# Two chunks per turn of the main loop, features without their padding columns, and no branches around q's sum

## The chip, the cores and the metric

The kernel runs on one core of one Trainium2 chip. The metric is the device time of one execution in microseconds, from the first to the last instruction on that core. TensorE multiplies matrices into PSUM, VectorE and ScalarE work on 128 partitions of SBUF, GpSimd does small arithmetic, and SyncE's queue issues the transfers.

## The reference

The input x has 8 images of 32 channels of 512 x 512. Two layers follow each other.

```
x = x + blur5x5(group_norm(x))                      # separable Gauss, reflected border
x = x + adder_conv3x3(quantise(group_norm(x)), w)   # 32 -> 32 channels, pad 1

quantise(v): integers q = round(clip(v * 128, -127, 127)), and the weights likewise
adder_conv:  out[f] = -sum over c, kh, kw of |q[c, i + kh, j + kw] - qw[f, c, kh, kw]|, times 1/128
```

## The kernel before

**The second layer** is the bulk. |a - b| is written as 2 max(a, b) - a - b, or as 2 relu(a - b) - a + b. For each output channel f and each of 9 taps a *feature* is made: max(q, w) by VectorE (`feat_d`, line 852) or relu(q - w) by ScalarE (`feat_a`, line 672), with w a value per partition. A partition is one input channel of one of four bands of 128 rows. A *chunk* is 16 rows of each band, so an image has 8 chunks and the kernel 64. A chunk has 32 x 9 = 288 features, in 8 units of 4 channels (36 features each).

**Layout.** q lies in HBM with one column of padding at each side, so its rows are QP = 514 wide. `xt` holds two chunks' worth of q (slots 0 and 1, by the parity of the chunk), each 18 rows of 514 in one run of bf16. A feature for tap (kh, kw) is made from 16 x 514 = 8224 elements in one run, which starts at row kh. The column shift kw is not in the feature: the matmuls that read it start kw elements further on (`sum_feature`, line 991). So a feature has 8224 columns of which the matmuls read 16 x 512. There are 4 slots for VectorE's features and 2 for ScalarE's.

**Summing.** TensorE sums over the input channels with 16 matmuls of 512 columns for each feature (four run side by side on 32 columns of the array), into `sums`. The sum of q itself, which both forms need, is added up once for each chunk, one chunk ahead: `sum_s`, 16 matmuls for each of the 9 taps (line 941), in the second half of the chunk at the steps in S_STEPS (106 to 138 of 144). Which slot of `xt` it reads depends on the parity of the chunk, and before the change two branches select it.

**The order** on each engine is written out by hand. `PREP_MAKERS` and `LATE_MAKERS` give for each feature the engine that makes it (D or A). TensorE sums the features in exactly that order, waits for each, and its last matmul on one frees the slot. A maker waits for a free slot (`feat_d_free`, `feat_a_free`).

**Preparation.** The first layer and the quantising of two channels (a group g) run in between: 18 groups ahead of the loop, then two groups within each of the first 55 chunks (`PREP_CHUNKS`): float32 blur matmuls at 48 steps (lines 908, 912), evictions (550), moments of the group on ScalarE (579, 584, 597), their means through TensorE (889, 890), VectorE's copies of them (lines 753 to 760) and the coefficients on GpSimd (498), the quantising (604) and the clipping (771). The last nine chunks have none of this, and make 219 features on VectorE and 69 on ScalarE in place of 224 and 64.

**Loops.** Each engine has its own counted loops: one for the chunks with preparation, one or two for the rest. In the loop the chunk's number k is a register, and so are the addresses into `xt` and the values waited for. The last unit's end of a chunk is done in the next chunk, under `If(k)` in the chunks with preparation.

## Time and profile before

| | |
|---|---|
| time, median of 3 runs | 33721.99 us (33687.02 to 33763.88) |
| the profiled execution's own time | 33743.52 us |
| its span | 33741.7 us |
| VectorE busy | 33076.8 us (98%) |
| ScalarE busy | 32565.7 us (97%) |
| TensorE matmuls busy | 27322.9 us (81%) |
| granted TensorE clock, mean | 0.945 of full speed |

The profile shows one execution. For a group of instructions its rows give the line, the engine, the operation, output<-inputs, the shape (partitions x elements for each partition), the count, then the busy time in us and the mean duration of one in ns, and last the idle time just ahead of them with what ended it. "PEld" is TensorE's loading of weights, "DVE" VectorE, "ACT" ScalarE, "POOL" GpSimd; "PEq" is TensorE's own sequencer.

### The profile page before, as it was taken

How to read it: one execution, taken by the hardware profiler on the slowest of the kernel's cores; microseconds unless marked ns; L12 is line 12 of the kernel's file. 1: busy time of each engine (PE TensorE's matmuls, PEld its weight loads, DVE VectorE, ACT ScalarE, POOL GpSimd, SP SyncE). 2: the span in 40 equal slices, each digit the busy share in tenths (PEclk: the TensorE clock that was granted, in tenths of full speed). 3: DMA queues.
4: the chain of work that ended last, by engine and by line, in shares of the span. 5: the costliest groups of instructions: out<-in, count | busy, mean ns of one | idle time of the engine just before them, and what ended most of it. 6: DMA issues, size and time to landing. Idle time of an engine off the chain costs nothing.

```text
span 33741.7 us, 745266 instructions
## 1 busy us (share of the span) xinstructions
PE 27322.9 (81%) x319724; PEld 9858.5 (29%) x320300; DVE 33076.8 (98%) x15360; ACT 32565.7 (97%) x7918; POOL 3035.5 (9%) x1161
## 2 busy tenths in 40 slices
PE   8888888888888888888888888888888888766666
PEld 2222222222222222222322222223222222222222
DVE  5999999999999999999999999999999999999999
ACT  5999999999999999999999999999999999999999
POOL 2110000101000011011000000100010001000000
PEclk8999999999999999999999999999999999999899
DMA  4111111111111111111111111111111111111110
GB/s 134 40 45 47 40 43 44 45 43 40 49 43 41 43 46 43 42 40 49 43 40 43 46 43 43 40 49 43 40 45 44 43 43 40 43 23 22 23 25 17
DMA packets 706863, 1447.61 MB, mean 43 GB/s; under 512 B 152852, under 2 KB 284436, under 8 KB 695376
## 3 DMA queue, kind: packets, MB, share of 16 engines
q1 hardware_dynamic: 703568, 1398.62, 16.4%
q8 instruction: 2685, 43.99, 0.6%
q14 instruction: 610, 5.00, 0.1%
HBM read 694.31 MB, written 672.14 MB: 40 GB/s over the span
## 4 chain that ended last, share of the span: by engine, by line
DVE 43%; issue 39%; PE 10%; ACT 6%; POOL 2%; DVEq 0%; ACTq 0%; DMA 0%; SPq 0%; POOLq 0%; PEld 0%
DVE feat_d L852 42%; ACT feat_a L672 6%; PE sums L991 6%; PE blurred L908 2%; POOL coef L498 1%; POOL spread L498 1%; PE blurred L912 1%; PE sums L927 0%; PE sums L928 0%; ACT res L609 0%; PE sums L934 0%; DVE q_int L771 0%; DVEq L851 0%; PE sums L1002 0%; PE blurred L927 0%
## 5 line engine op out<-in xcount | busy, mean ns | idle before, releaser
L852 DVE TENSOR_SCALAR feat_d<-xt,qw 128x8224 bf16 x14291 | 32527.3, 2354 | 244.6 <-PE sums L991 239.9
L672 ACT ACTIVATE feat_a<-xt,neg_qw 128x8224 bf16 (+1 forms) x4141 | 29365.1, 7155 | 701.4 <-PE sums L991 690.4
L991 PE MATMUL sums<-feat_d,sel 128*32 128x512 bf16 x228656 | 15600.7, 402 | 3842.0 <-DVE feat_d L852 3735.0
L991 PEld LDWEIGHTS sums<-feat_d,sel 128*32 128x32 bf16 x228656 | 5479.6, 100 | 14610.6 <-DVE feat_d L852 8574.3
L991 PE MATMUL sums<-feat_a,sel 128*32 128x512 bf16 x66256 | 4804.7, 414 | 1971.5 <-ACT feat_a L672 1967.5
L908 PE MATMUL blurred<-xin,kept 128*128 128x512 f32 x7040 | 3952.1, 643 | 0.0
L991 PEld LDWEIGHTS sums<-feat_a,sel 128*32 128x32 bf16 x66256 | 1658.2, 102 | 5002.2 <-ACT feat_a L672 2653.7
L498 POOL TENSOR_TENSOR spread<-x_stats,moment 128x1 f32<-128x1 f32 x257 | 779.1, 3031 | 24431.5 <-DVE moment L754 19893.4
L908 PEld LDWEIGHTS blurred<-xin,kept 128*128 128x128 f32 x7040 | 1062.3, 188 | 1523.4 <-issue 1486.9
L498 POOL TENSOR_TENSOR coef<-moment,neg_half 128x1 f32<-128x1 f32 x257 | 1259.6, 4901 | 1626.0 <-DVE moment L756 841.3
L912 PE MATMUL blurred<-halo,kept 20*128 20x512 f32 x1760 | 1022.4, 661 | 0.0
L908 PE MATMUL blurred<-xin,centre 128*128 128x512 f32 x1760 | 990.4, 645 | 0.0
L1002 PE MATMUL sums<-res,kept 128*128 128x512 f32 x2048 | 973.3, 598 | 0.0
L550 ACT ACTIVATE xin<-blurred,coef 128x512 f32<-128x512 f32 (+1 forms) x660 | 602.6, 913 | 77.3 <-PE blurred L912 77.3
L941 PE MATMUL blurred<-xt,sel 128*32 128x512 bf16 x9216 | 631.4, 395 | 0.9 <-DMA xt<-q_scratch 0.9
L609 ACT ACTIVATE res<-sums,bias 128x1024 f32<-128x1024 f32 x512 | 564.6, 1103 | 4.1 <-PE sums L1002 4.0
L498 POOL TENSOR_TENSOR coef<-moment,coef 128x1 f32<-128x1 f32 x386 | 558.3, 1446 | 68.9 <-POOL coef L498 68.7
L1002 PEld LDWEIGHTS sums<-res,kept 128*128 128x128 f32 x2048 | 394.5, 193 | 326.0 <-issue 253.1
L604 ACT ACTIVATE q_int<-xin,coef 128x4096 int16<-128x4096 f32 x120 | 457.0, 3809 | 12.5 <-POOL coef L498 12.5
L498 POOL TENSOR_TENSOR spread<-spread 128x1 f32<-128x1 f32 x257 | 438.5, 1706 | 46.1 <-POOL spread L498 46.1
L597 ACT ACTIVATE q_int<-xin,x_stats 128x4096 bf16<-128x4096 f32 x110 | 410.3, 3730 | 3.6
L584 ACT ACTIVATE q_int<-xin,x_stats 128x4096 bf16<-128x4096 f32 x110 | 409.4, 3722 | 1.8
(115 smaller groups left out, 4252.0 us busy)
## 6 DMA issues: line engine op xcount, KB each, us to landing
res<-x_scratch SPq DMA_DIRECT2D x4096, 64.0 KB, 2.1
out<-res SPq DMA_DIRECT2D x4096, 64.0 KB, 1.9
xin<-x SPq DMA_DIRECT2D x122, 2048.0 KB, 9.4
x_scratch<-xin SPq DMA_DIRECT2D x120, 2048.0 KB, 7.5
xt<-q_scratch SPq DMA_DIRECT2D x256, 578.2 KB, 9.4
q_scratch<-q_int SPq DMA_DIRECT2D x256, 514.0 KB, 8.9
halo<-xin SPq DMA_DIRECT2D x2310, 12.0 KB
xt<-x SPq DMA_DIRECT2D x8, 2048.0 KB, 9.4
```

The source lines that it names most:

```text
L498: return lambda: nc.gpsimd.tensor_tensor(o, a, b, op)
L550: nc.scalar.activation(rows_of[p][:, first:end, 2:2 + W], blurred[:, bank:bank + end - first, :], ACT.Identity, bias=coef1[:, p % 2, 1:2], ...
L597: nc.scalar.activation(junk(g), rows_of[p][:, :, 2:2 + W], ACT.Square, bias=x1_stats[:, 0:1], accum_out=x1_stats[:, 1:2]).then_inc(x1_seen, 1)
L604: nc.scalar.activation(q_int[:, :, 2:2 + W], rows_of[p][:, :, 2:2 + W], ACT.Identity, bias=coef2[:, 1:2], scale=coef2[:, 0:1]).then_inc(q_ ...
L609: nc.scalar.activation(res[:, u % 2, :], sums[:, u % 2, :], ACT.Identity, bias=bias[:, int(late), u:u + 1]).then_inc(sums_free, 1)
L672: nc.scalar.activation(feat_a[:, slot, :], xt[:, bass.ds(source + (tap // 3) * QP, FEAT)], ACT.Relu, bias=neg_qw[:, (u * FU + f) * TAPS + ...
L852: nc.vector.tensor_scalar(feat_d[:, slot, :], xt[:, bass.ds(source + (tap // 3) * QP, FEAT)], qw[:, (u * FU + f) * TAPS + tap:(u * FU + f) ...
L908: nc.tensor.matmul(dst, m, rows_of[p][:, i, s:s + W], start=(s == 0), stop=False)
L912: nc.tensor.matmul(dst, halo_m, halo[:, band, :], start=False, stop=True).then_inc(tile_blurred, 1)
L941: ins = nc.tensor.matmul(blurred[32 * j:32 * j + 32, r, :], sel[:, s * (FU + 1) + FU, :], xt[:, at:at + W], start=(tap == 0 and s == 0), s ...
L991: ins = nc.tensor.matmul(sums[32 * j:32 * j + 32, u % 2, r * W:(r + 1) * W], sel[:, s * (FU + 1) + f, :], feat[:, slot, at:at + W], start= ...
L1002: ins = nc.tensor.matmul(sums[:, u % 2, r * W:(r + 1) * W], ident, res[:, u % 2, r * W:(r + 1) * W], start=False, stop=True)
```

## The change

It has three parts.

1. **Features of 16 rows of 512.** The feature is made from 16 rows of 512 elements with a step of 514 between rows, starting at row kh and column kw of `xt`, and is written as one run of 8192. The matmuls then start at a multiple of 512 for every tap. This holds in all 64 chunks. The slots of `feat_d` and `feat_a` shrink from 8224 to 8192 columns.
2. **Two chunks in the loop's body.** On ScalarE, VectorE and TensorE the loop over the 55 chunks with preparation becomes a loop of 27 turns with two chunks each, and one chunk of its own behind it, in which k is the constant 54. In the body the slot of `xt` is fixed by the place of the chunk, so it is no register any more. `If(k)` is left in the first place of the body only. `begun_early(g)` takes over from the test for an integer, since a group number is now a constant in chunk 54 too. SyncE and GpSimd keep their loops.
3. **No branches around q's sum** in the chunks with preparation: `sum_s` for the slot that the place gives stands there alone. The last nine chunks keep the two branches.

```diff
+def begun_early(g):
+
+    return isinstance(g, int) and g <= AHEAD
...
-        feat_d = sb("feat_d", [P, D_SLOTS, FEAT], BF16)
-        feat_a = sb("feat_a", [P, A_SLOTS, FEAT], BF16)
+        feat_d = sb("feat_d", [P, D_SLOTS, ROWS * W], BF16)
+        feat_a = sb("feat_a", [P, A_SLOTS, ROWS * W], BF16)
...
+        def taken(source, tap):
+
+            kh, kw = tap // 3, tap % 3
+            return xt[:, bass.ds(source + kh * QP, FEAT)].rearrange("p (r c) -> p r c", c=QP)[:, :, kw:kw + W]
+
+        def feature(feat, slot):
+            return feat[:, slot, :].rearrange("p (r c) -> p r c", c=W)
 
...
                 act.wait_ge(x1_ready, 8 * g + 8)
-                parts = PAIRS if isinstance(g, int) else X1_PARTS
...
-            def iteration(k, prep, first):
+            def iteration(k, prep, first, parity=None, pair=None):
                 pattern = early if prep else late
-                source = act.snap((k % 2) * XT)
+                source = act.snap((k % 2) * XT) if parity is None else parity * XT
...
-                        nc.scalar.activation(feat_a[:, slot, :], xt[:, bass.ds(source + (tap // 3) * QP, FEAT)], ACT.Relu,
+                        nc.scalar.activation(feature(feat_a, slot), taken(source, tap), ACT.Relu,
...
+                        elif prep and pair is not None:
+                            with act.If(pair):
+                                evict_unit(UNITS * k - 1, UNITS - 1, False)
                         elif prep:
-                            with act.If(k):
-                                evict_unit(UNITS * k - 1, UNITS - 1, False)
+                            evict_unit(UNITS * k - 1, UNITS - 1, False)
...
-            chunks(0, PREP_CHUNKS, True, False)
+            with nc.Fori(0, PREP_CHUNKS // 2, engines=(mybir.EngineType.Activation,), hint_back_edge=True) as pair:
+                for parity in range(2):
+                    k = act.snap(2 * pair + parity)
+                    act.wait_ge(xt_loaded, 64 * k + 64)
+                    iteration(k, True, False, parity, None if parity else pair)
...
-            def iteration(k, prep):
+            def iteration(k, prep, parity=None):
                 pattern = early if prep else late
-                source = dve.snap((k % 2) * XT)
+                source = dve.snap((k % 2) * XT) if parity is None else parity * XT
...
-                        nc.vector.tensor_scalar(feat_d[:, slot, :], xt[:, bass.ds(source + (tap // 3) * QP, FEAT)],
+                        nc.vector.tensor_scalar(feature(feat_d, slot), taken(source, tap),
...
-            chunks(0, PREP_CHUNKS, True)
+            with nc.Fori(0, PREP_CHUNKS // 2, engines=(mybir.EngineType.DVE,), hint_back_edge=True) as pair:
+                for parity in range(2):
+                    k = dve.snap(2 * pair + parity)
+                    dve.wait_ge(xt_loaded, 64 * k + 64)
+                    iteration(k, True, parity)
...
-                kw = tap % 3
                 for s in range(SETS):
                     for r in range(RPB):
                         for j in range(QUAD):
-                            at = ((SETS * j + s) * RPB + r) * QP + kw
+                            at = ((SETS * j + s) * RPB + r) * W
...
-            def iteration(k, prep, last):
+            def iteration(k, prep, last, place=None, pair=None):
                 pattern = early if prep else late
-                parity = pe.snap(k % 2)
+                parity = pe.snap(k % 2) if place is None else None
...
+                        elif prep and pair is not None:
+                            with pe.If(pair):
+                                finish_unit(UNITS * k - 1, k - 1, UNITS - 1)
                         elif prep:
-                            with pe.If(k):
-                                finish_unit(UNITS * k - 1, k - 1, UNITS - 1)
+                            finish_unit(UNITS * k - 1, k - 1, UNITS - 1)
...
-                        with pe.If(parity):
-                            sum_s(0, at_tap, at_tap == TAPS - 1)
-                        with pe.If(1 - parity):
-                            sum_s(1, at_tap, at_tap == TAPS - 1)
+                        if place is not None:
+                            sum_s(1 - place, at_tap, at_tap == TAPS - 1)
+                        else:
+                            with pe.If(parity):
+                                sum_s(0, at_tap, at_tap == TAPS - 1)
+                            with pe.If(1 - parity):
+                                sum_s(1, at_tap, at_tap == TAPS - 1)
...
-            chunks(0, PREP_CHUNKS, True, False)
+            with nc.Fori(0, PREP_CHUNKS // 2, engines=(mybir.EngineType.PE,), hint_back_edge=True) as pair:
+                for place in range(2):
+                    k = pe.snap(2 * pair + place)
+                    pe.wait_ge(xt_loaded, 64 * k + 64)
+                    iteration(k, True, False, place, None if place else pair)
```

On **TensorE**, in the second half of a chunk with preparation, at a step of q's sum that is not the first. `L991` are the matmuls of a feature, `L941` those of q's sum, of which only one of the two groups runs. Before:

```order
L991 MATMUL sums<-feat_d,sel 32x512 x15
L1049 COMPARE_AND_BRANCH
L941 MATMUL blurred<-xt,sel 32x512 x16
L1049 UNCONDITIONAL_BRANCH
L1051 COMPARE_AND_BRANCH
L941 MATMUL blurred<-xt,sel 32x512 x16
L1051 UNCONDITIONAL_BRANCH
L1027 REGISTER_ALU
L991 MATMUL sums<-feat_d,sel 32x512 [waits feat_d_ready]
```

The same place in the changed kernel, where line 1015 sums a feature and line 966 is q's sum:

```order
L1051 REGISTER_ALU
L1015 MATMUL sums<-feat_d,sel 32x512 [waits feat_d_ready]
L1015 MATMUL sums<-feat_d,sel 32x512 x15
L966 MATMUL blurred<-xt,sel 32x512 x16
L1051 REGISTER_ALU
```

The four branch instructions and the group that was jumped over are gone; the matmuls that run are the same.

On **VectorE**, at the end of a chunk with preparation and the start of the next. Before, where line 859 is the loop:

```order
L851 REGISTER_ALU
L852 TENSOR_SCALAR feat_d<-xt,qw 128x8224 [waits feat_d_free]
L851 REGISTER_ALU
L852 TENSOR_SCALAR feat_d<-xt,qw 128x8224 [waits feat_d_free]
L859 REGISTER_ALU
L859 COMPARE_AND_BRANCH
L859 UNCONDITIONAL_BRANCH
```

In the changed kernel, between the two chunks of the body, where line 872 makes a feature:

```order
L872 TENSOR_SCALAR feat_d<-xt,qw 128x8192 [waits feat_d_free]
L886 ISA
L871 ISA [waits xt_loaded]
L872 TENSOR_SCALAR feat_d<-xt,qw 128x8192 [waits feat_d_free]
L871 REGISTER_ALU
L872 TENSOR_SCALAR feat_d<-xt,qw 128x8192 [waits feat_d_free]
```

No branch stands there, and the feature has 32 elements less; the number and order of the features are the same.

## Rows read from the trace of the kernel before

**Rows 1.** The page: busy time of each engine, and the span in 40 slices.
```profile
PE 27322.9 (81%) x319724; PEld 9858.5 (29%) x320300; DVE 33076.8 (98%) x15360; ACT 32565.7 (97%) x7918; POOL 3035.5 (9%) x1161
...
PE   8888888888888888888888888888888888766666
...
DVE  5999999999999999999999999999999999999999
ACT  5999999999999999999999999999999999999999
```

**Rows 2.** Busy time by stretch: chunks with preparation, then the last nine chunks.
```profile
723.70:29238.40 28514.70, 23676.50 (x275486) 8443.64 (x275972) 28223.91 (x13090) 27714.49 (x6819) 2848.45 (x990) 0.95 0.17 43
29238.40:33729.40 4491.00, 3054.66 (x42993) 1206.70 (x43074) 4478.81 (x1972) 4465.38 (x711) 0.00 (x0) 0.91 0.11 23
```

**Rows 3.** Groups of instructions by line and shape: making and summing features.
```profile
L852 DVE TENSOR_SCALAR feat_d<-xt,qw 128x8224 bf16 x14291 | 32527.3, 2354 | 244.6 <-PE sums L991 239.9 <-PEq L982 2.8
L672 ACT ACTIVATE feat_a<-xt,neg_qw 128x8224 bf16 x4072 | 28877.7, 7155 | 696.9 <-PE sums L991 690.4 <-PEq L983 4.2
L991 PE MATMUL sums<-feat_d,sel 128*32 128x512 bf16 x228656 | 15600.7, 402 | 3842.0 <-DVE feat_d L852 3735.0 <-issue 16.9
L991 PE MATMUL sums<-feat_a,sel 128*32 128x512 bf16 x66256 | 4804.7, 414 | 1971.5 <-ACT feat_a L672 1967.5
```

**Rows 4.** Timeline of VectorE, a stretch of nine features with no wait.
```profile
5998.25 20.52 DVE L852 TENSOR_SCALAR feat_d<-xt,qw 128x8224 bf16 x9
```

**Rows 5.** Waits of VectorE: line, for whom, us in total, times, longest.
```profile
DVE feat_d L852 <- PE sums L991: 239.9, 200, 5.1
DVE moment L756 <- PE scal L890: 143.5, 29, 10.1
DVE moment L760 <- PE scal L890: 107.9, 33, 10.3
```

**Rows 6.** VectorE's other groups by shape, those near the feature's form.
```profile
L771 DVE TENSOR_SCALAR q_int<-q_int 128x4096 bf16<-128x4096 int16 x128 | 156.0, 1219 | 15.2 <-ACT q_int L604 15.2
L735 DVE TENSOR_SCALAR qw<-qw,small 128x288 f32<-128x288 f32 x1 | 0.4, 370 | 0.0
L736 DVE TENSOR_SCALAR qw<-qw 128x288 f32<-128x288 f32 x1 | 0.3, 310 | 0.0
L801 DVE SCALAR_TENSOR_TENSOR feat_d<-feat_d 128x2048 f32<-128x2048 f32 x36 | 82.3, 2286 | 0.6
L793 DVE TENSOR_TENSOR feat_d<-xin 128x2048 f32<-128x2048 f32 x20 | 45.8, 2290 | 2.4 <-DVE feat_d L801 2.4
```

**Rows 7.** The line that makes VectorE's features: durations in ns, min/median/max.
```profile
L852 DVE TENSOR_SCALAR feat_d<-xt,qw x14291: 2337/2353/2397, 723.7 to 33727.0; 128x8224 bf16 x199
```

**Rows 8.** ScalarE's groups by shape: sums over a tile, and the eviction of x1.
```profile
L597 ACT ACTIVATE q_int<-xin,x_stats 128x4096 bf16<-128x4096 f32 x110 | 410.3, 3730 | 3.6
L550 ACT ACTIVATE xin<-blurred,coef 128x512 f32<-128x512 f32 x440 | 339.4, 771 | 77.3 <-PE blurred L912 77.3
L550 ACT ACTIVATE xin<-blurred,coef 128x1024 f32<-128x1024 f32 x220 | 263.2, 1196 | 0.0
```

**Rows 9.** Matmul durations in ns, min/median/max: q's sum, then the features' sum.
```profile
L941 PE MATMUL blurred<-xt,sel x9216: 376/379/634, 715.5 to 33224.8; 128*32 128x512 bf16 x197
...
L991 PE MATMUL sums<-feat_d,sel x228656: 376/383/635, 726.1 to 33730.1; 128*32 128x512 bf16 x200
```

**Rows 10.** Timeline from 11.0613 ms, all engines, around one step of q's sum.
```profile
11061.32 1.41 PEld L991 LDWEIGHTS sums<-feat_d,sel 128*32 128x32 bf16 x28 [0.19 <-issue]
11062.84 0.76 PEld L941 LDWEIGHTS blurred<-xt,sel 128*32 128x32 bf16 x16
11063.06 1.04 PE L941 MATMUL blurred<-xt,sel 128*32 128x512 bf16 x16
11063.72 0.76 PEld L991 LDWEIGHTS sums<-feat_d,sel 128*32 128x32 bf16 x16
11063.93 1.04 PE L991 MATMUL sums<-feat_d,sel 128*32 128x512 bf16 x16
```

**Rows 11.** Timeline from 11.043 ms: a place where VectorE waits for TensorE.
```profile
11043.90 0.36 PEld L991 LDWEIGHTS sums<-feat_a,sel 128*32 128x32 bf16 x12 [4.08 <-ACT feat_a L672]
11043.91 1.69 PE L991 MATMUL sums<-feat_a,sel 128*32 128x512 bf16 x16 [3.59 <-ACT feat_a L672]
...
11045.37 3.88 PE L991 MATMUL sums<-feat_d,sel 128*32 128x512 bf16 x48
...
11047.35 9.17 DVE L852 TENSOR_SCALAR feat_d<-xt,qw 128x8224 bf16 x4 [1.73 <-PE sums L991]
```

More of the change, by code:

```diff
@@ L541, in junk @@
             def junk(g):
-                return early_junk if isinstance(g, int) else q_out[:, :, 2:2 + W]
+                return early_junk if begun_early(g) else q_out[:, :, 2:2 + W]
             def x1_tiles(g, p, n):
@@ L572, in x_sum @@
                     act.wait_ge(x_loaded, 16 * (g - AHEAD) + 16)
-                if not isinstance(g, int):
+                if not begun_early(g):
                     act.wait_ge(q_stored, 32 * (g - 1))
@@ L582, in x_square @@
             def x_square(g, p):
-                act.wait_ge(act_step, 1 if isinstance(g, int) and g == 0 else 2 * g)
+                act.wait_ge(act_step, 1 if begun_early(g) and g == 0 else 2 * g)
                 nc.scalar.activation(junk(g), rows_of[p][:, :, 2:2 + W], ACT.Square, bias=x_stats[:, 0:1],
@@ L588, in x1_square @@
                 act.wait_ge(x1_ready, 8 * g + 8)
-                parts = PAIRS if isinstance(g, int) else X1_PARTS
+                parts = PAIRS if begun_early(g) else X1_PARTS
                 nc.scalar.activation(x1_junk[:, 0:parts], x1_part[:, 0:parts], ACT.Identity, scale=-1.0 / GROUP_N,
@@ L592, in x1_square @@
                 act.wait_ge(act_step, 2 * g + 3)
-                if isinstance(g, int):
+                if begun_early(g):
                     act.wait_ge(x_seen, g + 2)
@@ L601, in quantise @@
                 act.wait_ge(coefs2_ready, g + 1)
-                if isinstance(g, int) and g:
+                if begun_early(g) and g:
                     act.wait_ge(q_stored, 32 * g)
@@ L693, in chunks @@
                     iteration(k, prep, first)
-            chunks(0, PREP_CHUNKS, True, False)
+            with nc.Fori(0, PREP_CHUNKS // 2, engines=(mybir.EngineType.Activation,), hint_back_edge=True) as pair:
[3 more added lines that the diff above has]
+                    iteration(k, True, False, parity, None if parity else pair)
+            chunks(PREP_CHUNKS - 1, PREP_CHUNKS, True, False)
             chunks(PREP_CHUNKS, PREP_CHUNKS + 1, False, True)
@@ L861, in chunks @@
                     iteration(k, prep)
-            chunks(0, PREP_CHUNKS, True)
+            with nc.Fori(0, PREP_CHUNKS // 2, engines=(mybir.EngineType.DVE,), hint_back_edge=True) as pair:
[3 more added lines that the diff above has]
+                    iteration(k, True, parity)
+            chunks(PREP_CHUNKS - 1, PREP_CHUNKS, True)
             chunks(PREP_CHUNKS, N_CHUNKS, False)
@@ L1059, in chunks @@
                     iteration(k, prep, last)
-            chunks(0, PREP_CHUNKS, True, False)
+            with nc.Fori(0, PREP_CHUNKS // 2, engines=(mybir.EngineType.PE,), hint_back_edge=True) as pair:
[3 more added lines that the diff above has]
+                    iteration(k, True, False, place, None if place else pair)
+            chunks(PREP_CHUNKS - 1, PREP_CHUNKS, True, False)
             chunks(PREP_CHUNKS, N_CHUNKS - 1, False, False)
```

## The prediction

> **What bounds the kernel now.** I read the page first, for the engine that is never idle. VectorE is busy in nine tenths or more of every slice but the first, and so is ScalarE; TensorE has room [rows 1]. The busy time by stretch then splits the span into its two regimes. The 55 chunks with preparation take 28514.7 us and the last nine 4491.0 [rows 2]. The groups by line say what VectorE does: 14291 features (55 x 224 + 9 x 219) of 2354 ns, and 4141 on ScalarE of 7155 ns (4072 in the row, 69 in a form of their own) [rows 3].
>
> A mean duration is not yet a cost, since neighbours can overlap. The timeline of a stretch without waits shows nine features in 20.52 us [rows 4]. The last takes 2.35, so the eight before it were (20.52 - 2.35) / 8 = 2.271 us apart, 0.08 less than each one lasts. At this spacing the features alone need 12320 x 2.271 = 27979 us of the 28515, which is 98.1%, and 1971 x 2.271 = 4476 of the last 4491, which is 99.7%. So VectorE's features set the time in both stretches. What is left over with preparation is some 536 us. The waits name most of it: 239.9 us before features, all for TensorE to free a slot, and 143.5 and 107.9 us before two copies of a mean [rows 5]; the rest is clipping and small operations.
>
> ScalarE is close behind: 697 us of waiting for slots in the whole kernel, some 11 us a chunk [rows 3]. TensorE waits for VectorE 3735 us and for ScalarE 1968 us in its matmuls of features [rows 3]. That is the cover for anything that it gains or loses.
>
> **The change part by part.**
>
> *Shorter features on VectorE.* Each loses 32 of 8224 elements. The rate comes from two rows of the same operation on 16-bit data: the clip takes 1219 ns for 4096 elements, the feature 2354 for 8224 [rows 3, 6]. The feature has its weight as a value per partition and the clip has constants. The pair of lines 735 and 736, alike but for that, prices it at 370 - 310 = 60 ns [rows 6]. So (2354 - 60 - 1219) / (8224 - 4096) = 0.2604 ns an element, and 32 elements are 8.3 ns. For 14291 features this is 14291 x 8.33 = **119 us** (102.6 with preparation, 16.4 in the last nine chunks). It lies on the path wherever VectorE goes from feature to feature without a wait.
>
> *Breaks between rows.* The old source was one run, the new one is 16 rows. The clip reads and writes 8 rows of 512 out of 516. Its duration less 4096 elements at 0.2604 is 152 ns. The nearest run without breaks is line 801, with 2286 ns for 2048 float32; line 793, which reads rows of 512, has 2290 [rows 6]. So four breaks in each source cost 0 to 4 ns, 1 ns a break at most, and the clip, whose 152 ns has room for no more than a few ns of breaks beside the start of an instruction, points to none. My value is 0. The other end is 16 x 1 = 16 ns a feature, +229 us, which would more than eat the gain. I take the end near 0 because the clip is the same operation in the same data type, and keep the half of the gain (60 us) as the range's inner part for it.
>
> *An odd start.* For kw = 1 the source starts at an odd element, that is 2 bytes past a multiple of 4. Counted from the maker lists, 4727 of VectorE's features are of this kind (and 1417 of ScalarE's). Before, VectorE only ever started at an even one. No row shows VectorE doing so on 16-bit data. What rows show is that the start within a row is indifferent in steps of one row (1028 bytes): all 14291 features, over the three rows kh, lie between 2337 and 2397 ns [rows 7]. TensorE does read from odd starts: q's sum always with kw, at a median of 379 ns beside 383 for the features [rows 9]. The low end is 0. The high end is that VectorE passes half as many elements in a cycle: 8192 x 0.2604 = 2133 ns more for each of the 4727. I take 0, and say so as my choice, not as something shown; the high end is a rival below.
>
> This is where the Trainium skill speaks against the change. "Advanced Engine Details and Errata", section VectorE Performance Modes (2x-1p Requirements), asks for a start address aligned to 4 bytes, and by it the kw = 1 features would run at half the rate. "Vector Engine (DVE) Microarchitecture Reference", section 5.1, reports for the chip that 4-byte alignment made no difference. No run here shows which holds.
>
> *Shorter features on ScalarE.* From the feature and a tile's sum of squares, (7155 - 3730) / 4128 = 0.830 ns an element, so 32 are 26.6 ns [rows 3, 8]. The eviction of x1 has the same slope from one row to two, (1196 - 771) / 512 = 0.830 with a break more, so breaks are free there [rows 8]. A chunk with preparation sheds 64 x 26.6 = 1.70 us on ScalarE and 224 x 8.33 = 1.87 on VectorE. ScalarE falls behind by 0.17 us a chunk, against 11 us that it waits. It adds nothing to the sum, and takes nothing.
>
> *No branches around q's sum: 0.* The timeline at such a step, with TensorE in full flow, has weights of a feature to 11062.73, then q's sum at 11062.84 to 11063.60, then the next feature at 11063.72 [rows 10]. The step to the next group is 0.11 and 0.12 us across the branches, and the 16 matmuls of each group take the same 1.04 us. Nothing is lost at the branches, and TensorE has the waits named above in any case. The rule that speaks for a gain is in "Runtime: NRT & Kernel Launch", section Instruction fetch mechanics: a taken branch can leave what has been fetched and stall. If that held here, TensorE's late frees would be among VectorE's waits, and the price is that of the second rival. The 0.11 us above goes against it.
>
> *Two chunks in the body, a fixed slot: 0.* VectorE's idle time before features is 244.6 us, of which 239.9 is for slots and one piece of 2.8 for TensorE's own sequencer [rows 3]. So 64 starts of a chunk, each behind a jump back, cost VectorE nothing that shows. With half as many jumps there is nothing to win; a body twice as long adds one more passage into new code, about that one 2.8 us at most. That addresses come from a constant and not a register cannot help, since features already overlap by 0.08 us [rows 4].
>
> *What the waits give back.* One wait is drawn out in the timeline: TensorE idles 3.59 us for a feature of ScalarE's, runs the next 16 matmuls in 1.69 us and 48 more in 3.88 (they take 1.04 per 16 elsewhere), and VectorE, with its four slots full, waits 1.73 us [rows 10, 11]. Such a wait is timed by ScalarE's 7.155 us, which shrinks by 0.027, while VectorE would have made three features and shed 0.025 to 0.03 at the same time, and TensorE's share does not shrink at all. So at each of the 200 waits before features and 62 before those two copies [rows 5] some 0.03 us of VectorE's gain is lost: 262 x 0.03 = **8 us**.
>
> **Sum.** 119 - 8 = 111 us less. The profiled execution took 33743.5, so its like would take 33632.5. It lies 21.5 us above the median, well inside the spread of the runs, so against the median the forecast is 33722 - 111 = **33611 us**, 0.33% less. A difference under 0.2% (67 us) can hardly be told from no change in this kernel, whose three runs spread over 77 us.
>
> **The rivals.**
>
> 1. *The rows eat the gain.* A break costs 0.5 ns or so, or an odd start one cycle in each row. 16 x 0.5 = 8 ns cancels the 8.3. The time stays at 33722, give or take 40. For it: the 4 ns between lines 801 and 793. Against it: the clip's 152 ns [rows 6].
> 2. *Waits vanish with the branches.* If TensorE frees slots late because of its branches, VectorE's 239.9 us of waiting [rows 5] would go in part or whole: 33611 - 240 = 33371 at the far end, half of it 33491. Against it: the flow across the branches [rows 10], and the wait drawn out in rows 11, which begins with ScalarE and not with a branch.
> 3. *Slower: odd starts run at half rate.* 4727 x 2133 ns = 10083 us on the path, 33611 + 10083 = 43694. In between any fixed price p for each odd start counts 4727 times; the change is slower from p = 111 / 4.727 = 23 ns on. For it: no row has such a start on VectorE. Against it: the steady duration over starts that differ by 1028 bytes [rows 7], and TensorE's indifference [rows 9], though neither is this engine at this offset.
>
> **How the numbers follow.** I give the forecast 0.64, rival 1 0.12, rival 2 0.11, rival 3 0.13 (0.08 of it at half rate, 0.05 at less). Of the forecast's share 0.02 falls within 0.2%, where breaks take half of the gain and the runs add to it. Faster: 0.64 - 0.02 + 0.11 = 0.73. Same: 0.12 + 0.02 = 0.14. Slower: 0.13. The range goes from 33500, where about half of rival 2's waits have gone, to 33730, which holds rival 1. It leaves out rival 3 and half of rival 2, a little under 0.2. The forecast's own range is 33560 to 33670: the breaks at half the gain above, and the spread of runs at either side.
>
> **What the profile after would show.** VectorE's features of 128x8192 at 2345 or 2346 ns, with little more between least and most than before; a least and most far apart would be rival 3, and an unmoved mean rival 1. ScalarE's at 7128. Features still 0.08 us closer than they last. VectorE's waits before features near 240 us; under 120 would be rival 2. The stretch of 55 chunks shorter by some 95 us and the last nine by 16, so the gain must be there too, where no branch was taken away. I would be wrong if the odd start has a price, if breaks do, or if shifted timing lets TensorE's slower stretches meet VectorE's full slots more often than 200 times.

## The result

The changed kernel takes 33586.5 us (median of 6 runs, 33532.9 to 33622.8), the kernel before 33730.2 in the same job (6 runs, 33687.0 to 33763.9). The ratio is 0.9958, with a 95% interval of 0.9946 to 0.9970: 101 to 182 us faster. The forecast was 33611 in a range of 33500 to 33730. The profiled execution took 33622.8, against 33743.5 before: 121 us less, where 111 were forecast.

Where the time went, by stretch (the changed kernel's chunks with preparation, then its last nine), to be held against [rows 2]:

```profile
723.70:29140.00 28416.30, 23499.43 (x275490) 8418.58 (x275986) 28152.83 (x13091) 27586.06 (x6820) 2720.35 (x990) 0.95 0.17 44
29140.00:33609.00 4469.00, 3007.97 (x42945) 1147.95 (x43024) 4461.73 (x1970) 4445.67 (x711) 0.00 (x0) 0.92 0.11 22
```

The changed kernel's first feature starts at 719.6 us and the one before's at 723.7, so its stretches lie 4 us earlier than the windows. Counted from feature to feature, the chunks with preparation take 98.6 us less (28514.7 and 28416.1) and the last nine 17.2 (4488.6 and 4471.4), where 95 and 16 were forecast. The gain is there in the last nine chunks too, which have lost neither loop nor branches. VectorE's and ScalarE's features, by line and shape (the form of the last nine chunks is a row of its own), and TensorE's sum; [rows 3] is their counterpart:

```profile
L872 DVE TENSOR_SCALAR feat_d<-xt,qw 128x8192 bf16<-128x8192 bf16 x12320 | 27977.5, 2348 | 203.6 <-PE sums L1015 198.1 <-PEq L1007 2.8
L685 ACT ACTIVATE feat_a<-xt,neg_qw 128x8192 bf16<-128x8192 bf16 x3589 | 25338.6, 7119 | 623.9 <-PE sums L1015 614.9 <-PEq L1008 4.3 <-issue 3.8
L1015 PE MATMUL sums<-feat_d,sel 128*32 128x512 bf16 x228656 | 15440.2, 399 | 4163.0 <-DVE feat_d L872 4131.0 <-issue 11.2
...
L872 DVE TENSOR_SCALAR feat_d<-xt,qw 128x8192 bf16 x1971 | 4466.5, 2348 | 7.3 <-PE sums L1015 7.2
```

VectorE's features fell from 2354 to 2348 ns, not to 2345.5; ScalarE's from 7155 to 7119, not to 7128. VectorE's waits, against [rows 5]:

```profile
DVE feat_d L872 <- PE sums L1015: 205.3, 180, 4.8
DVE moment L776 <- PE scal L915: 156.0, 39, 9.6
DVE moment L780 <- PE scal L915: 82.8, 18, 14.9
```

239.9 us became 205.3, and the two copies' 251 became 239. So VectorE's features shed less than forecast, and its waits fell where they were to give a little back; in the sum the two cancel. The experiments take them one by one.

**How exact a feature's time is.** The recorded duration of a feature differs by up to 12 ns between programs that differ elsewhere (medians of 2342 to 2354 ns for features of 8192 with an even start), while the spacing does not (2263 in each). Where a chunk of the last nine passes without a wait, its row in VectorE's timeline holds 219 features, or nearly. Before, then the changed kernel:

```profile
31265.29 479.36 DVE L852 TENSOR_SCALAR feat_d<-xt,qw 128x8224 bf16 x211 [1.61 <-PE sums L991]
```

```profile
31154.85 496.27 DVE L872 TENSOR_SCALAR feat_d<-xt,qw 128x8192 bf16 x219 [0.64 <-PE sums L1015]
```

(479.36 - 2.35) / 210 = 2.2715 us and (496.27 - 2.35) / 218 = 2.2657 us: 5.8 ns less for each feature. In what follows spacing means this.

### The profile page after: what moved, and what is told of

Its sections match the earlier page's. It is cut to its first block, busy times and chain, and to the rows that moved or that the text cites. A ratio compares the mean times of both kernels' runs of the same rounds, so it can differ in the third digit from the quotient of the medians.

```text
span 33621.0 us, 742955 instructions
## 1 busy us (share of the span) xinstructions
PE 27100.9 (81%) x319724; PEld 9775.2 (29%) x320300; DVE 32992.8 (98%) x15360; ACT 32421.0 (96%) x7918; POOL 2906.5 (9%) x1161
## 4 chain that ended last, share of the span: by engine, by line
DVE 49%; issue 35%; PE 10%; ACT 4%; POOL 2%; DVEq 0%; SPq 0%; DMA 0%; ACTq 0%; PEld 0%; POOLq 0%
DVE feat_d L872 48%; PE sums L1015 5%; ACT feat_a L685 4%; PE blurred L933 2%; POOL spread L511 1%; POOL coef L511 1%; PE blurred L937 1%; PE sums L952 0%; PE sums L953 0%; PE sums L959 0%; DVE q_int L791 0%; DVEq L871 0%; DVE feat_d L821 0%; PE sums L1026 0%; ACT res L622 0%
## 5 line engine op out<-in xcount | busy, mean ns | idle before, releaser
L872 DVE TENSOR_SCALAR feat_d<-xt,qw 128x8192 bf16<-128x8192 bf16 (+1 forms) x14291 | 32443.9, 2348 | 210.9 <-PE sums L1015 205.3
L685 ACT ACTIVATE feat_a<-xt,neg_qw 128x8192 bf16<-128x8192 bf16 (+1 forms) x4141 | 29220.6, 7120 | 638.9 <-PE sums L1015 629.9
L1015 PE MATMUL sums<-feat_d,sel 128*32 128x512 bf16 x228656 | 15440.2, 399 | 4163.0 <-DVE feat_d L872 4131.0
L1015 PEld LDWEIGHTS sums<-feat_d,sel 128*32 128x32 bf16 x228656 | 5407.3, 100 | 14864.9 <-DVE feat_d L872 8873.6
L1015 PE MATMUL sums<-feat_a,sel 128*32 128x512 bf16 x66256 | 4691.1, 407 | 1770.4 <-ACT feat_a L685 1767.2
L511 POOL TENSOR_TENSOR spread<-x_stats,moment 128x1 f32<-128x1 f32 x257 | 767.8, 2987 | 24447.0 <-DVE moment L774 19664.1
L511 POOL TENSOR_TENSOR coef<-moment,neg_half 128x1 f32<-128x1 f32 x257 | 1129.7, 4396 | 1642.7 <-DVE moment L780 860.1
```

Of the source, the lines that this page charges most:

```text
L511: return lambda: nc.gpsimd.tensor_tensor(o, a, b, op)
L685: nc.scalar.activation(feature(feat_a, slot), taken(source, tap), ACT.Relu, bias=neg_qw[:, (u * FU + f) * TAPS + tap:(u * FU + f) * TAPS + ...
L872: nc.vector.tensor_scalar(feature(feat_d, slot), taken(source, tap), qw[:, (u * FU + f) * TAPS + tap:(u * FU + f) * TAPS + tap + 1], None, ...
L1015: ins = nc.tensor.matmul(sums[32 * j:32 * j + 32, u % 2, r * W:(r + 1) * W], sel[:, s * (FU + 1) + f, :], feat[:, slot, at:at + W], start= ...
```

## The experiments

Each kernel has 4 to 11 runs beside the kernel before, on the same chip. The four jobs ran on four chips: rows only, loop only, even starts and one run in the first; the spreads on VectorE in the kernel before, in the changed kernel and with one run, and the odd taps, in the second; the pauses, the padded slots and rows only with the spreads on VectorE in the third; pauses with odd taps in the fourth. The median of the kernel before lay between 33642 and 33782 us from job to job, so times compare within a job and ratios across them. A ratio is not quite the quotient of two medians, and can lie 0.001 from it.

### What the parts are worth

**Rows only** (the kernel before, with the features of 16 rows of 512 and the matmuls' start without kw, and nothing else of the change):

> The kernel before with only the features of 16 rows of 512; one chunk in the loop's body and the branches around q's sum stay. In the changed kernel VectorE's features take 2345 ns for kw = 0 and 2, and 2353 ns for kw = 1, as long as all took before. Theory A (the features do all of it: 9564 features 8.3 ns shorter are 80 us on the path, the rest comes from TensorE, which sums a feature in 873 ns in place of 886 where they follow each other without a wait, and so from shorter waits): ratio to before about 0.996, 33590 us. Rival B (the features give their 80 us, the loop and the missing branches the other 60): ratio 0.9976, about 33650 us.

Measured: 33658 us, ratio 0.9969 (0.9958 to 0.9981). That lies between theory A's 0.996 and rival B's 0.9976, and the quotient of the medians is 0.9978; the six runs spread over 114 us. So this run alone decides nothing.

**Loop and no branches only.** The changed kernel with the old feature back:

```diff
-                        nc.vector.tensor_scalar(feature(feat_d, slot), taken(source, tap),
+                        nc.vector.tensor_scalar(feat_d[:, slot, :], xt[:, bass.ds(source + (tap // 3) * QP, FEAT)],
...
```

ScalarE's feature, the slots of 8224 columns and the matmuls' start with kw come back likewise.

> The changed kernel with the old features of one run of 8224: what is left of the change is the loop with two chunks and q's sum without branches. Theory A: no difference from before, ratio 0.9995 to 1.0005, VectorE's waits before features near 240 us. Rival B: ratio 0.998, about 33670 us, and waits near 180 us.

Measured: 33757 us, ratio 1.0008 (0.9999 to 1.0017); VectorE waits 224.9 us before features. So the loop of two chunks and the missing branches alone gain nothing, as the forecast had it. Rival B wanted 60 us from them, and is out. But the rows alone came to 0.9969 and not to the whole change's 0.9958. The intervals overlap; the difference is taken up below.

### The odd start

**Even starts.** In the changed kernel the tap's columns start at 0 where they should at 1:

```diff
-            kh, kw = tap // 3, tap % 3
+            kh, kw = tap // 3, 2 * (tap % 3 == 2)
```

> The changed kernel in which the features with kw = 1 are made from columns that start at kw = 0, so that no start is odd (that third of the features holds other data; everything else is as it was). Theory A (the odd start costs one cycle a row and read port, 8.3 ns a feature): all of VectorE's features at 2345 ns, and 4727 x 8.3 = 39 us less than the changed kernel, about 33547 us. Rival (those features are longer for another reason, their place in the order or the slot they go to): the features at their places stay at 2353 ns and the time stays at that of the changed kernel.

**One run of 8192**, without breaks between rows and with an even start:

```diff
-            return xt[:, bass.ds(source + kh * QP, FEAT)].rearrange("p (r c) -> p r c", c=QP)[:, :, kw:kw + W]
+            return xt[:, bass.ds(source + kh * QP, ROWS * W)].rearrange("p (r c) -> p r c", c=W)
```

> The changed kernel in which each feature is made from one run of 8192 elements from the start of row kh, so that the source has no breaks and starts even (other data in all features; the output of a feature and all else is as it was). Theory A (breaks between rows are free): VectorE's features 2345 ns as in the kernel with even starts, and the same time, about 33547 us; ScalarE's 7120 ns as in the changed kernel. Rival (each break costs something, which the mean hides): VectorE's below 2345 ns, say 2337, ScalarE's below 7120, and the time another 40 us or more lower.

The same timeline row in both, first even starts, then one run:

```profile
31140.14 495.67 DVE L872 TENSOR_SCALAR feat_d<-xt,qw 128x8192 bf16 x219 [0.86 <-PE sums L1015]
```

```profile
31483.47 495.60 DVE L872 TENSOR_SCALAR feat_d<-xt,qw 128x8192 bf16 x219 [1.46 <-PE sums L1015]
```

A chunk has 73 odd features in the last nine. Taking their odd start away saves 496.27 - 495.67 = 0.60 us, or 8.2 ns for each. Taking the breaks away as well saves 0.07 us on 219 features, 0.3 ns each. **Breaks are free, and an odd start costs 8 ns, all that such a feature had gained.** That is the spacing feature by feature too, over the whole trace: 2263 ns for kw = 0 and 2, 2271 for kw = 1 as for all before. So the change sheds 9564 x 8.3 = 80 us on VectorE and not 119. The size is what two more elements in each of the 16 rows would cost at the slope of 0.2604 ns (16 x 2 x 0.2604 = 8.3). That is arithmetic and no mechanism; why an odd start costs this is not shown.

Two pages of the Trainium skill stood against each other here. "Advanced Engine Details and Errata" would have the feature at half rate, 2133 ns more; the trace has 8. "Vector Engine (DVE) Microarchitecture Reference", section 5.1, has 4-byte alignment make no difference; that holds for the rate, but not for the last 8 ns.

The times asked another question. Even starts took 33573 us (0.9948, 0.9935 to 0.9961), 13 below the changed kernel by the medians and 34 by the ratios, which is within the noise of either. One run took 33426 (0.9903, 0.9889 to 0.9917), another 147 us less at the same spacing. The expectation had both at 33547. Something worth 150 us was not in the features.

### The lottery on GpSimd

A chunk of the changed kernel without trouble takes some 514 us, many take 518 and more. In the timeline of one that takes 518.8, GpSimd makes the spread of a group just behind VectorE's copy of the mean:

```profile
4748.86 0.14 DVE L774 COPY moment<-scal 128x1 f32<-128x1 f32 x1
...
4748.92 11.41 DVE L872 TENSOR_SCALAR feat_d<-xt,qw 128x8192 bf16<-128x8192 bf16 x5
4749.18 11.21 POOL L511 TENSOR_TENSOR spread<-x_stats,moment 128x1 f32<-128x1 f32 x1 [176.37 <-DVE moment L774]
...
4760.56 0.19 POOL L511 TENSOR_TENSOR spread<-spread 128x1 f32<-128x1 f32 x1 [0.18 <-POOL spread L511]
4760.81 0.50 PEld L914 LDWEIGHTS scal<-spread,kept 128*128 128x128 f32 x2 [8.94 <-POOL spread L511]
...
4763.70 2.35 DVE L872 TENSOR_SCALAR feat_d<-xt,qw 128x8192 bf16<-128x8192 bf16 x1 [1.68 <-PE sums L1015]
```

The same place one chunk later:

```profile
5272.41 11.41 DVE L872 TENSOR_SCALAR feat_d<-xt,qw 128x8192 bf16<-128x8192 bf16 x5
5272.67 2.13 POOL L511 TENSOR_TENSOR spread<-x_stats,moment 128x1 f32<-128x1 f32 x1 [161.71 <-DVE moment L774]
...
5274.98 2.09 POOL L511 TENSOR_TENSOR spread<-spread 128x1 f32<-128x1 f32 x1 [0.18 <-POOL spread L511]
```

A difference of two 128x1 tensors takes 11.21 us in the one and 2.13 in the other, under the same five features of VectorE. With VectorE idle the like takes 0.19. The 2.13 ends when VectorE's first feature ends, the 11.21 when the fifth does, where the run of features is broken by a copy. Nothing lies in between: in the six kernels that leave GpSimd's work and VectorE's run of five as they were, all 150 differences that took over 5 us ended where the run ended, each 0.04 to 0.06 us behind it. Of the other 1170 all but 35 ended as closely behind the first feature; the 35 met a break in VectorE's run and took under 1 us. So GpSimd waits for VectorE, and when it misses the first change from one feature to the next it is held until the run is over. Which of the two comes looks like a lottery: the number held differs from kernel to kernel. TensorE meanwhile waits 8.94 us for the spread (and 8.45 in its matmuls) and falls behind, and VectorE's slots run full. The Trainium skill has a rule that fits: by "SBUF — State Buffer", section Who interferes with whom, VectorE in its two-port modes and GpSimd exclude each other for whole instructions. The rows agree with it for one feature (2.13 us). Why a missed change costs the whole run is not shown.

GpSimd's first operation on a group's coefficients is held in the same way, more seldom and for longer. One such row of the kernel before:

```profile
6326.32 61.25 POOL L498 TENSOR_TENSOR coef<-moment,neg_half 128x1 f32<-128x1 f32 x1 [7.01 <-DVE moment L756]
```


Over the trace, differences of more than 5 us (of 220 with the preparation) number 28 before, 27 in the changed kernel, 36 with rows only, 22 with loop only, 29 with even starts and 8 with one run. Coefficient operations of more than 20 us number 7, 6, 15, 13, 9 and 2 in the same order. Call both *held*. Sorted by them, the 55 chunks with preparation come apart:

| | held | chunks without one, mean us | chunks with one or more, mean us |
|---|---|---|---|
| before | 35 | 515.4 (25 chunks) | 521.0 (30) |
| changed | 33 | 513.8 (23) | 518.7 (32) |
| rows only | 51 | 513.2 (10) | 519.5 (45) |
| loop only | 35 | 515.6 (24) | 520.7 (31) |

A chunk with a held operation is 5 to 6 us longer. So the one run, with 10 held operations where even starts has 38, saves some 28 x 5 = 140 us by them, an estimate; that is most of its 147. Why it has so few is open. The profiled execution of rows only took 86 us more than the changed kernel's because it had 51 in place of 33: in the chunks without one it is no slower (513.2 and 513.8). And loop and branches gain nothing there (515.6 and 515.4).

**Spreads on VectorE.** Both small operations move behind the copy, in the kernel before and in the changed one:

```diff
+            def spread_of(g, stats, mean, at, apart, done):
+                nc.vector.tensor_tensor(spread[:, at:at + 1], stats[:, 0:1], mean, ALU.subtract).then_inc(apart, 1)
+                dve.wait_ge(apart, g + 1)
+                nc.vector.tensor_tensor(spread[:, at + 1:at + 2], spread[:, at:at + 1], spread[:, at:at + 1], ALU.mult).then_inc(done, 1)
...
-                chain(at, spread_x, spread1)
...
-                chain(at, spread_x1, spread2)
```

> The kernel before with the two small operations that make a spread (a difference and its square, 128x1, twice a group) on VectorE in place of GpSimd. In all kernels so far GpSimd's difference takes 2.13 us, and in some 20 to 35 cases of 220 more than 5 us (11.2 us in the chunk drawn out), namely until VectorE's unbroken run of features ends; TensorE waits for it, and VectorE then waits for slots. Theory C (this waiting is most of VectorE's idle time with preparation, and a lottery on top of every variant's time): faster than before by 200 to 350 us, ratio 0.990 to 0.994, VectorE's waits before features under 120 us, those before the copies of the second mean under 60 us. Rival D (the waits are those of a slow ScalarE feature, as the prediction had it): waits stay within 20% of 240 us, and the added work on VectorE (8 small operations a chunk, about 0.15 us each and two waits on itself) makes it slower, ratio 1.001 to 1.003.

Measured: 33568 us, ratio 0.9932 (0.9919 to 0.9946). Its waits of VectorE:

```profile
DVE feat_d L848 <- PE sums L987: 83.9, 90, 2.1
DVE moment L756 <- PE scal L886: 78.6, 11, 15.7
```

Rival D is out: 239.9 us fell to 83.9, though VectorE's work grew. The waits of the copies of the second mean, 143.5 + 107.9 before, were to fall under 60 and fell to 116.8 + 78.6. The rest is not in the loop at all. Before the first feature, at 723.7 us, the kernel before has

```profile
DVE moment L756 <- PE scal L890: 128.2, 19, 10.1
DVE moment L760 <- PE scal L890: 66.7, 9, 10.3
```

or 195 us, where the move changes nothing; within the loop the copies' 56 us went to 0.

> The changed kernel with the same move. Theory C: with the lottery gone the change is worth what its features shed, 9564 x 8.3 ns = 80 us, and a little for TensorE's faster sums: 80 to 110 us below the kernel before with the same move (ratio between the two 0.9967 to 0.9976). Rival D: as above, slower than the changed kernel by 0.1 to 0.3%. Rival E (the loop and the branches matter once the waits are gone): more than 130 us below the kernel before with the same move.

Measured: 33526 us, ratio 0.9920 (0.9906 to 0.9933). **With the spreads on VectorE the change is worth 42 us** (33568 - 33526, the runs at 33554 to 33583 and 33501 to 33536), not the 80 to 110 expected. One coefficient operation is held in the first and none in the second. Its waits:

```profile
DVE feat_d L868 <- PE sums L1011: 105.1, 181, 1.9
```

21 us of the 80 are waited away again before features. The two profiled executions lie 57 us apart (33583.0 and 33525.9), as 80 - 21 has it; that the medians have 15 less is within the spread of the runs.

**One run, spreads on VectorE:**

> The kernel with features from one run of 8192 (other data in the features) and the spreads on VectorE. Alone the one run was 150 us below the kernel with even starts at the same spacing of VectorE's features (2263 ns in both), with 11 in place of 41 blocked operations of GpSimd. Theory C (those 150 us were the lottery): with the spreads on VectorE it lies only 4727 x 8.3 = 39 us below the changed kernel with the same move, within 20 us. Rival (a source without breaks has a gain of its own that the durations do not show): 120 us or more below it.

Measured: 33471 us, ratio 0.9907 (0.9891 to 0.9922), 55 below the changed kernel with the same move. The odd starts are 39 of these, so 16 are left for the one run itself, where it was 147 over even starts. So theory C holds, within the 20 us that it allowed.

**Rows only, spreads on VectorE:**

> The kernel before with only the features of 16 rows and the spreads on VectorE: against the changed kernel with the same move it shows what two chunks in the body and the missing branches are worth with the lottery out. Theory A (nothing): 33526 us give or take 15, ratio to before 0.992. Rival E (some of the change's gain is theirs): 33545 or more, ratio 0.9926 or more.

Measured: 33494 us, ratio 0.9943 (0.9929 to 0.9956) in a job whose kernel before took 33679. The profiled executions' spans are 33517.7 here and 33524.1 for the changed kernel with the move. The bounds disagree: the ratio lies on rival E's side of 0.9926, the time below theory A's 33511. Both compare with another chip. The neighbour in the same job is the changed kernel with the move and padded slots, below: it has the loop and lacks the branches, and took 33522, which is 28 more. The chunks with preparation take 514.7 us here and 514.8 in the changed kernel with the move. So no gain of loop and branches shows there either.

**Pauses on VectorE.** GpSimd keeps its work, and VectorE's run of features is broken by memsets of one column:

```diff
+                if step in PAUSE_STEPS:
+                    nc.vector.memset(pause[:, PAUSE_STEPS.index(step):PAUSE_STEPS.index(step) + 1], 0.0)
```

> The changed kernel with GpSimd's work where it was, and six memsets of 128x1 a half chunk on VectorE behind the first places after the two copies of a first mean (steps 86 to 88 and 120 to 122), so that VectorE's run of features is broken by an operation that is no feature. They cost 12 x 0.07 us a chunk, 46 us in all. Theory C (GpSimd gets through only between features and sometimes misses the short change from one to the next): the break lets it in, none of GpSimd's differences takes over 5 us, and the time falls by up to 150 us, less the 46: ratio to before 0.991 to 0.995. Rival (it is the count of features in a row or the memory itself that holds GpSimd, or a small operation is no break): some 20 to 35 still take over 5 us and the time is 20 to 50 us above the changed kernel, ratio 0.997.

Measured: 33462 us, ratio 0.9932 (0.9919 to 0.9946). GpSimd's rows, first the changed kernel (line 511), then this one (line 513):

```profile
L511 POOL TENSOR_TENSOR spread<-x_stats,moment 128x1 f32<-128x1 f32 x257 | 767.8, 2987 | 24447.0 <-DVE moment L774 19664.1 <-DVE moment L778 4782.7
```

```profile
L513 POOL TENSOR_TENSOR spread<-x_stats,moment 128x1 f32<-128x1 f32 x257 | 534.3, 2079 | 24396.7 <-DVE moment L776 19749.6 <-DVE moment L780 4647.0
```

The first memset stands behind the first feature after the copy. No difference took over 5 us and one coefficient operation over 20, the mean fell from 2987 to 2079 ns, and VectorE's waits before features from 205.3 to 105.1 us. The chunks with preparation lie at 511.6 to 517.0 us, where those of the changed kernel lay at 512.4 to 524.6. One more kind of instruction on the engine that bounds the kernel makes it faster (0.9932 against 0.9958), though it takes no work from GpSimd: that shows the mechanism more directly than the move did.

### The sizes that were off

**Padded slots.** The changed kernel with the spreads on VectorE, its features written with rows of 514 in the slot:

```diff
-            return feat[:, slot, :].rearrange("p (r c) -> p r c", c=W)
+            return feat[:, slot, :].rearrange("p (r c) -> p r c", c=QP)[:, :, 0:W]
...
-                            at = ((SETS * j + s) * RPB + r) * W
+                            at = ((SETS * j + s) * RPB + r) * QP
```

> The changed kernel with the spreads on VectorE, whose features of 16 rows of 512 are written into slots with rows of 514, so that the matmuls start where they did before the change for kw = 0. Where features follow each other TensorE starts one each 886 ns before the change and 873 after. If that is the start of the row in the slot: 886 again, and the time some us above the kernel with dense slots (TensorE gives back 288 x 0.013 = 3.7 us a chunk at the places where VectorE waits for it): ratio between the two 1.0003 to 1.001. If it is the odd start of kw = 1: 873 stays, and no difference. ScalarE's features, 33 ns shorter after the change where 26.6 were worked out: 7017 ns apart if that is due to the length, 7024 if it is due to the dense slot.

Three rows of 48 matmuls of features in a flow: before, the changed kernel, and this one.

```profile
10018.87 2.79 PE L991 MATMUL sums<-feat_d,sel 128*32 128x512 bf16 x48
```

```profile
10002.64 2.76 PE L1015 MATMUL sums<-feat_d,sel 128*32 128x512 bf16 x48
```

```profile
10007.95 2.80 PE L1011 MATMUL sums<-feat_d,sel 128*32 128x512 bf16 x48
```

Reading from rows 512 apart is what makes TensorE 1% faster; its median matmul is 383, 379 and 383 ns. ScalarE, eight features in a row in the last chunks, before, changed, padded:

```profile
31007.15 56.50 ACT L672 ACTIVATE feat_a<-xt,neg_qw 128x8224 bf16 x8
```

```profile
31152.11 56.26 ACT L685 ACTIVATE feat_a<-xt,neg_qw 128x8192 bf16 x8
```

```profile
31043.73 56.30 ACT L674 ACTIVATE feat_a<-xt,neg_qw 128x8192 bf16 x8
```

Over the trace the spacings are 7050, 7017 and 7026 ns: 24 for the shorter feature (26.6 forecast) and 9 for the dense slot. The time was 33522 us, ratio 0.9952 (0.9939 to 0.9966), against 33494 for dense slots (rows only) in the same job. The two differ in the loop as well, and the intervals overlap: that TensorE's 1% is worth something is not shown.

### Two faster versions

**Odd taps to ScalarE.** ScalarE's spacing is the same for each kw. So the 36 pairs of tap and channel of a unit are dealt anew over its places, and each A gets one with kw = 1:

```diff
+    odd = iter(odd[:makers.count("A")])
+    rest = iter(even + list(spare))
+    return [next(odd) if who == "A" else next(rest) for who in makers]
```

> The changed kernel with the spreads on VectorE, and within each unit the taps and channels dealt anew to the 36 places, so that all of ScalarE's features have kw = 1; the places of D and A are the same. VectorE is left with 32 odd features a chunk in place of 74. ScalarE's do not care (7016 ns apart for each kw). If the odd start alone costs 8.3 ns: 55 x 42 x 8.3 ns and about as much a chunk in the last nine, 22 us less than without the new deal, ratio between the two 0.9993, and the spacing of VectorE's features 2263.9 ns in place of 2265.6. If the price hangs on the place in the order: no difference and 2265.6.

Measured: 33483 us, ratio 0.9910 (0.9895 to 0.9925), 43 below the kernel without the new deal, twice what the spacing gives. The profiled spans lie 39 us apart, and 15 of these are over before the first feature, which starts at 711.2 us in place of 726.3. The deal does nothing there: this start lies between 708.7 and 727.2 us from kernel to kernel. What is left, 24 us, is the 22 of the spacing.

**Pauses and the new deal together:**

> The changed kernel with the pauses on VectorE (ratio 0.9932 alone) and the taps dealt anew so that all of ScalarE's features have kw = 1 (22 us by 42 x 8.3 ns a chunk, 43 us as measured). If the two add: ratio to before 0.992 to 0.9926, some 250 us under the kernel before, no GpSimd difference over 5 us, VectorE's features 2263.9 to 2264.5 ns apart. If the new deal's gain was chance: 0.9932 again.

Measured: 33444 us, ratio 0.9944 (0.9931 to 0.9958). The chunk of 219 features:

```profile
31467.53 495.98 DVE L887 TENSOR_SCALAR feat_d<-xt,qw 128x8192 bf16 x219 [0.45 <-PE sums L1030]
```

(495.98 - 2.35) / 218 = 2.2644 us, in the range expected. The ratio missed the 0.992 to 0.9926 expected, and the 250 us were 198: by the ratios the deal adds nothing to the pauses (0.9944 and 0.9932, the intervals overlap). The kernel before took only 33642 in this job, the least of all. The profiled span is 33436.7 us against 33456.2 with the pauses alone, on another chip. So the spacing is as expected, and that the two gains add is not shown. This is the shortest median of the kernels that compute the whole, but the lowest ratio among them is that of the odd taps with the spreads on VectorE, 0.9910.

## Why the prediction came out

The time lay in the range and the direction was right, in part by luck. By its steps:

- **What bounds the kernel.** VectorE's features set both stretches: right. What it said of the left over 536 us was not. It counted the copies' 143.5 + 107.9 us to them, of which 195 lie ahead of the first feature, outside that stretch, so the 62 places where gain is lost were too many as well. And it took the waits for those of a slow ScalarE feature [rows 11]. Such waits exist, and can be part of the 83.9 us left with the spreads on VectorE. But two thirds of the 239.9 hung on GpSimd, which the forecast never looked at.
- **Shorter features on VectorE, 8.3 ns.** The slope was right, for the 9564 features with an even start.
- **Breaks, 0.** Right: 0.3 ns a feature.
- **An odd start, 0.** This step failed. The choice between 0 and half rate had a third outcome, 8 ns, which takes 39 of the 119 us. Rival 1 named it, "an odd start one cycle in each row", but priced it for all features; it holds for a third of them. Rival 3's fixed price p is 8, far from the 23 at which the change turns slower.
- **ScalarE 26.6 ns, without effect.** 33 measured, 24 of them the length. No effect was seen.
- **Branches 0, two chunks 0.** Right: 1.0008 (0.9999 to 1.0017) alone. Rival 2 is out. The rule in the Trainium skill's "Runtime: NRT & Kernel Launch", section Instruction fetch mechanics, is that a taken branch stalls when its target is not among what has been fetched; no stall shows at these.
- **What the waits give back, 8 us.** Wrong in sign for the change as measured: VectorE's waits before features fell by 35 us and those of the copies by 12. With the spreads on VectorE it was too small: 21 us are given back there.
- **The sum, 111 us.** In the profiled executions the features shed 80 and the waits 47, which makes 127 where 121 were measured. So an odd start at 8 ns took 39 us off the forecast's 119, and shorter waits, which it did not foresee, made up for them. That is luck. By chunks: those without a held operation are 1.57 us shorter (1.25 by the features, the rest by shorter waits), 86 us for 55. Held operations, 33 in place of 35, give 12, the last nine chunks 17, the start 4; that is 119 of the 121. So little of the profiled gain is the draw of the lottery. Why a chunk without a held operation gains 1.57 us here and 0.61 with the spreads on VectorE is open beyond the waits named, and what the lottery did in the executions that were not profiled, whose medians lie 144 apart, is not on record.

## What to carry to other kernels

When an engine is busy 98% of the time, look at what the other 2% waits for before costing a change in its per-instruction time: here moving two small operations off GpSimd brought more (160 us between the profiled executions, 215 between the medians) than the whole change. A tiny GpSimd operation whose result is waited for does not belong under an unbroken run of VectorE's instructions like these; give it to VectorE, or break the run where it is due. Sort a loop's turns by such an event before comparing two kernels: a mean over all turns mixes the change with the draw. And when a forecast lands, compare its terms and not its sum.

## What the runs showed of the hardware

- VectorE's 16-bit feature from 16 rows of 512 that start at an odd element is spaced 2271 ns; from an even one 2263; breaks between rows cost nothing that shows.
- ScalarE's spacing does not depend on the odd start (medians of 7015 to 7016 ns for each kw), but on the slot it writes: a mean of 7017 dense and 7026 in rows of 514.
- TensorE's 48 matmuls of 512 columns take 2.76 us from rows 512 apart and 2.79 to 2.80 from rows 514 apart.
- GpSimd's difference of 128x1 takes 0.19 us with VectorE idle, 2.1 under features of 2.26 us, and 11.2 where it misses the first change, as long as the run of five lasts; no length in between was seen. With a memset of one column behind the first feature none of 220 took over 2.2 us.
- GpSimd's first coefficient operation takes up to 61 us under an unbroken run of features.
- One kernel's median moved by 140 us from job to job, each on another chip (33642 to 33782).
